# One quad of rows gets its whole prelu from ScalarE and VectorE in an attention-pooling kernel

### What does this kernel compute?

```python
def _L0_rec_ref(transformer_out, candidate, mask, W1, b1, a, W2, b2):
    cand_exp = jnp.broadcast_to(candidate[:, None, :], transformer_out.shape)
    att_input = jnp.concatenate([transformer_out, cand_exp, transformer_out * cand_exp], axis=-1)
    h = att_input @ W1 + b1                 # (512, 200, 384) @ (384, 128)
    h = jnp.where(h >= 0, h, a * h)         # prelu, a = 0.25
    scores = (h @ W2 + b2)[..., 0]
    scores = jnp.where(mask, scores, -jnp.inf)
    weights = jax.nn.softmax(scores, axis=-1)
    return jnp.einsum('bt,btd->bd', weights, transformer_out)
```

### Which lines change?

Rows 52 to 55 (quad 13) no longer have dots on x. ScalarE makes `relu(size*h)` for them, with `size = |1-a|` as its scale and a scaled bias; VectorE adds `slope*h` to each pair from the PSUM bank, in place; the dot of the result uses weights of its own. Seven small GpSimd operations prepare the constants. The bank of such a pair is free only when VectorE is done. The order of all else stays.

```diff
+            def prepare_whole():
+                nc.gpsimd.tensor_scalar(one_less_a[:, :], of("a"), -1.0, 1.0, ALU.mult, ALU.add).then_inc(whole_step, 1)
+                nc.gpsimd.tensor_scalar(twice[:, :], of("a"), 1.0, 2.0, ALU.is_le, ALU.mult).then_inc(whole_step, 1)
...
+                nc.gpsimd.tensor_tensor(whole_bias[:, :, :], seconds,
+                                        size[:, :].unsqueeze(2).to_broadcast([P, len(WHOLE_QUADS), QUAD]), ALU.mult
+                                        ).then_inc(whole_ready, 1)
+
             nc.gpsimd.memset(x_weights[:, :], 0.0).then_inc(columns_zeroed, 1)
             nc.gpsimd.memset(relu_weights[:, :], 0.0).then_inc(columns_zeroed, 1)
+            nc.gpsimd.memset(whole_weights[:, :], 0.0).then_inc(columns_zeroed, 1)
...
             mask_low_for(0)
+            prepare_whole()
             pool.wait_ge(const_ready, 1)
             mask_add_for(0)
             build_w(POOL_QUADS[3])
...
                     act.wait_ge(h_ready, pair + 1)
+                    if pair == WHOLE_PAIRS[0]:
+                        act.wait_ge(whole_ready, 1)
                     for row in range(pair * PAIR, (pair + 1) * PAIR):
+                        if row in WHOLE_ROWS:
+                            at, i = divmod(WHOLE_ROWS.index(row), QUAD)
+                            done = nc.scalar.activation(relu[:, row, :], hidden_of(row), ACT.Relu,
+                                                        bias=whole_bias[:, at, i:i + 1], scale=size[:, :])
+                            continue
...
+            def make_whole(quad):
+                for pair in range(quad * QUAD_PAIRS, (quad + 1) * QUAD_PAIRS):
+                    rows = slice(pair * PAIR, (pair + 1) * PAIR)
+                    dve.wait_ge(relu_ready, pair + 1)
+                    nc.vector.scalar_tensor_tensor(
+                        relu[:, rows, :], hidden_bank(pair)[:, 0:PAIR * TOKENS].rearrange("p (r t) -> p r t", r=PAIR),
+                        slope[:, :], relu[:, rows, :], ALU.mult, ALU.add).then_inc(made_whole, 1)
...
             for k in range(SPREAD_GROUPS):
                 mask_and_max(k)
                 cut(k)
+                if k == SPREAD_GROUPS - 1:
+                    make_whole(WHOLE_QUADS[0])
                 invert_totals(2 * k)
                 weighted_sums(2 * k)
...
+                    if pair - H_BANKS in WHOLE_PAIRS:
+                        pe.wait_ge(made_whole, WHOLE_PAIRS.index(pair - H_BANKS) + 1)
...
                     pe.wait_ge(relu_ready, (GROUP_START[k] + r + 1) * QUAD_PAIRS)
+                    weights = relu_weights
+                    if GROUP_START[k] + r in WHOLE_QUADS:
+                        pe.wait_ge(made_whole, (WHOLE_QUADS.index(GROUP_START[k] + r) + 1) * QUAD_PAIRS)
+                        weights = whole_weights
...
             hidden(14)
-            x_dots(3, range(3))
+            x_dots(3, (0, 2))
             relu_dots(3, range(3))
             spread_half(5)
```

More of the change, by code:

```diff
@@ L48 @@
 W_HALF = TOKENS + 1
+WHOLE_QUADS = [13]
+WHOLE_PAIRS = [quad * 2 + i for quad in WHOLE_QUADS for i in range(2)]
+WHOLE_ROWS = [quad * QUAD + i for quad in WHOLE_QUADS for i in range(QUAD)]
 WARM_UPS = 10
@@ L103, in build @@
         w2_lin = sb("w2_lin", [P, 1])
+        whole_weights = sb("whole_weights", [P, PLACES * (USED + 1)])
+        one_less_a, twice, sign = sb("one_less_a", [P, 1]), sb("twice", [P, 1]), sb("sign", [P, 1])
+        slope, size = sb("slope", [P, 1]), sb("size", [P, 1])
+        whole_bias = sb("whole_bias", [P, len(WHOLE_QUADS), QUAD])
         wx = sb("wx", [P, 2])
@@ L163, in dot_weights, with relu_dot_weights @@
             return x_weights[:, row * USED:(row + 1) * USED]
-        def relu_dot_weights(place):
-            return relu_weights[:, place * USED:(place + 1) * USED]
+        def relu_dot_weights(weights, place):
+            return weights[:, place * USED:(place + 1) * USED]
         def slots_of(k):
@@ L195, in build @@
         w2_scaled, w2_placed = sem("w2_scaled"), sem("w2_placed")
+        whole_step, whole_ready, made_whole = sem("whole_step"), sem("whole_ready"), sem("made_whole")
         const_summed, const_ready = sem("const_summed"), sem("const_ready")
@@ L251, in build_w @@
                                         ALU.add).then_inc(pool_built, 1)
+            def prepare_whole():
+                nc.gpsimd.tensor_scalar(one_less_a[:, :], of("a"), -1.0, 1.0, ALU.mult, ALU.add).then_inc(whole_step, 1)
+                nc.gpsimd.tensor_scalar(twice[:, :], of("a"), 1.0, 2.0, ALU.is_le, ALU.mult).then_inc(whole_step, 1)
+                pool.wait_ge(whole_step, 2)
+                nc.gpsimd.tensor_scalar(sign[:, :], twice[:, :], 1.0, -1.0, ALU.mult, ALU.add).then_inc(whole_step, 1)
+                pool.wait_ge(whole_step, 3)
+                nc.gpsimd.tensor_tensor(size[:, :], one_less_a[:, :], sign[:, :], ALU.mult).then_inc(whole_step, 1)
+                nc.gpsimd.tensor_tensor(slope[:, :], of("a"), sign[:, :], ALU.mult).then_inc(whole_step, 1)
+                own = whole_weights[:, :].rearrange("p (r s) -> p r s", s=USED + 1)[:, :, 0:USED:PLACES]
+                nc.gpsimd.tensor_tensor(own, of("w2").unsqueeze(2).to_broadcast([P, PLACES, PARTS]),
+                                        sign[:, :].unsqueeze(2).to_broadcast([P, PLACES, PARTS]), ALU.mult
+                                        ).then_inc(whole_step, 1)
+                pool.wait_ge(whole_step, 6)
+                pool.wait_ge(bias_ready, 1)
+                blocks = slice(WHOLE_QUADS[0] // PLACES, BLOCKS)
+                seconds = bias[:, :].rearrange("p (j r) -> p j r", r=BLOCK_ROWS)[:, blocks, QUAD:2 * QUAD]
+                nc.gpsimd.tensor_tensor(whole_bias[:, :, :], seconds,
+                                        size[:, :].unsqueeze(2).to_broadcast([P, len(WHOLE_QUADS), QUAD]), ALU.mult
+                                        ).then_inc(whole_ready, 1)
             nc.gpsimd.memset(x_weights[:, :], 0.0).then_inc(columns_zeroed, 1)
             nc.gpsimd.memset(relu_weights[:, :], 0.0).then_inc(columns_zeroed, 1)
+            nc.gpsimd.memset(whole_weights[:, :], 0.0).then_inc(columns_zeroed, 1)
             pool.wait_ge(first_loaded, 16)
@@ L522, in x_dots @@
                     pe.wait_ge(bias_ready, 1)
-                elif quads.start == 0:
+                elif 0 in quads:
                     pe.wait_ge(max_ready, k)
@@ L538, in relu_dots @@
                     pe.wait_ge(relu_ready, (GROUP_START[k] + r + 1) * QUAD_PAIRS)
+                    weights = relu_weights
+                    if GROUP_START[k] + r in WHOLE_QUADS:
+                        pe.wait_ge(made_whole, (WHOLE_QUADS.index(GROUP_START[k] + r) + 1) * QUAD_PAIRS)
+                        weights = whole_weights
                     for g in range(QUAD):
-                        done = nc.tensor.matmul(scores(k, g), relu_dot_weights(place_of(k, r)),
+                        done = nc.tensor.matmul(scores(k, g), relu_dot_weights(weights, place_of(k, r)),
                                                 relu[:, row_of(k, r, g), :],
```

### What does the profiler show before the change?

How to read it: one execution, slowest core, us unless ns; L and a number is a source line. 1 busy time by engine, 2 the same in 40 slices (tenths; PEclk the granted TensorE clock), 3 DMA queues, 4 the chain that set the end, 5 groups by cost and what they waited for, 6 DMA issues and landing times.

```text
span 50.4 us, 1496 instructions; the slowest of 8 cores (49.9 to 50.4 us)
## 1 busy us (share of the span) xinstructions
PE 45.0 (89%) x550; PEld 33.1 (66%) x550; DVE 31.0 (61%) x166; ACT 26.6 (53%) x78; POOL 27.5 (54%) x36
## 2 busy tenths in 40 slices
PE   2999619999999999999999999999999999999600
PEld 1335316859875996976679699566988657578300
DVE  3007909999994362967946099497436927975230
ACT  0381000399990499695019969800896903827200
POOL 5209809999439829999991899993069200000000
PEclk9999999999999999999999999999999999999999
DMA  0499799999999999999976888761000000000000
GB/s 0 81 283 132 167 313 293 288 312 319 282 388 355 310 338 345 294 382 315 302 189 183 235 204 224 214 159 54 0 0 0 0 0 0 13 0 8 12 5 2
DMA packets 2770, 8.83 MB, mean 175 GB/s; under 512 B 419, under 2 KB 1452, under 8 KB 2508
## 3 DMA queue, kind: packets, MB, share of 16 engines
q1 hardware_dynamic: 2474, 8.50, 57.3%
q10 hardware_dynamic: 290, 0.24, 2.1%
HBM read 8.71 MB, written 0.03 MB: 173 GB/s over the span
## 4 chain that ended last, share of the span: by engine, by line
PE 78%; DMA 12%; SPq 2%; DVE 1%; issue 1%
PE h_bank L488 41%; DMA x<-x_in 12%; PE s_bank L530 12%; PE s_bank L540 11%; PE w_banks L562 3%; PE w_banks L488 3%; SPq L218 2%; PE h_bank L593 2%; PE h_bank L575 2%; PE s_bank L593 1%; PE w_banks L593 1%; DVE y_turned L418 1%; PE w_banks L511 1%; DVE inv_turned L412 0%; DVE turned L407 0%
## 5 line engine op out<-in xcount | busy, mean ns | idle before, releaser
L488 PE MATMUL h_bank<-x,w_eff 128*128 128x200 f32 x120 | 23.1, 341 | 1.6 <-DMA x<-x_in 1.5
L488 PEld LDWEIGHTS h_bank<-x,w_eff 128*128 128x128 f32 x120 | 19.9, 190 | 4.2 <-issue 2.1
L295 ACT ACTIVATE relu<-h_bank,bias 128x200 f32<-128x200 f32 x60 | 20.4, 435 | 1.5 <-PE h_bank L488 1.4
L399 DVE CUSTOM_DVE_ANT_0 product<-w_banks,x 128x200 f32<-128x200 f32 x48 | 13.9, 355 | 0.0
L245 POOL TENSOR_TENSOR w_eff<-first 128x512 f32<-128x512 f32 x10 | 10.4, 1041 | 5.8 <-DVE parts L380 3.7
L249 POOL TENSOR_TENSOR w_eff<-w_eff,first 128x512 f32<-128x512 f32 x10 | 12.7, 1273 | 0.8
L353 DVE SCALAR_TENSOR_TENSOR w_eff<-first,w_banks 128x128 f32<-128x128 f32 x24 | 6.6, 337 | 2.7 <-ACT w_banks L326 2.7
L530 PE MATMUL s_bank<-x,x_weights 128*12 128x200 f32 x128 | 6.6, 334 | 0.0
L540 PE MATMUL s_bank<-relu,relu_weights 128*12 128x200 f32 x128 | 6.4, 333 | 0.0
L308 ACT ACTIVATE exps<-neg_score,neg_max 128x200 f32<-128x200 f32 x3 | 1.4, 463 | 7.7 <-DVE neg_max L369 7.7
L540 PEld LDWEIGHTS s_bank<-relu,relu_weights 128*12 128x12 f32 x128 | 3.6, 93 | 1.6
(11 more groups left out here) (49 smaller groups left out, 28.5 us busy)
## 6 DMA issues: line engine op xcount, KB each, us to landing
x<-x_in SPq DMA_DIRECT2D x2, 1600.0 KB, 17.4
x_tok<-x_tok_in SPq DMA_DIRECT2D x2, 884.0 KB
x<-x_in SPq DMA_DIRECT2D x4, 400.0 KB, 8.2
x<-x_in SPq DMA_DIRECT2D x1, 800.0 KB, 10.5
x<-x_in SPq DMA_DIRECT2D x3, 200.0 KB, 6.2
x<-x_in SPq DMA_DIRECT2D x2, 100.0 KB, 2.7
first<-first_in ACTq DMA_DIRECT2D x1, 160.0 KB, 2.9
mask<-mask_in SPq DMA_DIRECT2D x1, 100.0 KB, 8.0
```

What stands on the lines that cost most here:

```text
L295: done = nc.scalar.activation(relu[:, row, :], hidden_of(row), ACT.Relu, bias=bias[:, row:row + 1])
L399: done = nc.vector.tensor_tensor_reduce(product[:, r * QUAD + g, :], places[:, r, g, 0:TOKENS], x[:, row, :], scale=1.0, scalar=0.0, op0=A ...
L488: done = nc.tensor.matmul(hidden_of(row), w_eff[:, row, :], x[:, row, :], start=True, stop=True)
```

### How long did it take before?

| what | value |
|---|---|
| time, median of 3 (lowest, highest) | 52.54 us (52.28, 52.71) |
| time of the profiled execution, its span on the slowest core | 52.56 us, 50.4 us |
| PE busy | 45.0 us, 89% |
| DVE, ACT, POOL busy | 31.0, 26.6, 27.5 us |
| granted TensorE clock, 34 to 50.4 us | 1.00 |
| chain that ended last: PE, DMA, DVE | 78%, 12%, 1% |
| PE waits over 0.2 us in the whole span | x 1.5, zeros 0.9, turned 0.3 us |
| PE busy in 34 to 46 us | 12.0 us of 12.0 |
| DVE weight build, 128x128 (L353), mean | 337 ns |
| ACT relu, 128x200 (L295), mean of one | 435 ns |
| POOL operation on 128x1 (L258), on 128x12 (L262) | 0.19 us, 0.22 us |
| POOL idle ahead of its first `mask_add` (L240) | 1.51 us |

### What was predicted before the run?

TensorE was taken to bound the kernel where the change acts; of 0.38 us saved in its dots, 0.15 to 0.2 us was to remain after waiting for VectorE's last sum, giving 52.4 us, range 52.0 to 52.85.

### What happened to the run time?

New time over old: 1.0123, so slower.

The kernel takes 53.09 us after the change, against 52.49 us for the kernel before in the same comparison: a ratio of 1.0123, 95% interval 1.008 to 1.0165. The forecast was 52.4 us, between 52.0 and 52.85. In some executions of either kernel some cores show a lower granted clock and the time is up to 6 us longer; the ratios and the means here are those of the others.

What follows compares the result with a forecast made beforehand.

Steps and rivals of the forecast that it cites:

- TensorE bounds this part: From 34.9 us to its last sums the chain is almost all TensorE's own work, without waits from 34.9 to 44.8 us.
- four rows' dots on x are worth 0.38 to 0.4 us: TensorE's stream: 24 dot instructions take 1.21 us; removing 8 of them, on the chain, saves 0.38 to 0.4 us.
- VectorE's operation on a pair takes 0.68 us: Two VectorE operations on 400 columns, ahead of its reciprocal at 38.27 us, estimated at 0.68 us each.
- ScalarE's relus keep their length: ScalarE's eight relus, run from 35.94 to 38.59 us before the change, take no longer with it.
- it was to miss this wait narrowly: TensorE's instructions for quad 14's second pair, from about 38.8 us, just miss the new wait on their bank.
- 0.15 to 0.2 had been forecast: Gain left of 0.38 us: the spread ends near 41.95 to 42.0 us, against 42.09.
- what is left of the 0.38 us: Five spread products wait for VectorE's last weighted sum, ending about 41.75 us, so some 0.15 to 0.2 us remains.
- GpSimd's small operations fill time in which it waits: Seven GpSimd operations of 0.2 us each fill its 1.51 us wait for row constants; any excess has slack before quad 7.
- The strongest way to the slower side: If a VectorE operation takes 1 us, sums end 0.6 us later and the kernel takes 52.9 us; slower: chance 0.10.
- the two stalls: TensorE stalls at quad 14 and again at the spread if a VectorE operation takes 1 us rather than 0.68.

### Why was the prediction wrong?

The change made the kernel 1.2% slower (53.09 against 52.49 us) where 52.4 us and no difference of note had been forecast. The main cause, and over half of the loss, lies outside the span that the profile shows: device time less the longest core's span rose from 2.11 to 2.44 us, 0.33 us. What brought this is the presence of the change's added instructions, not their work: the streams of the engines other than TensorE grew from 343 to 355 instructions, and the last two of the twelve were enough, also when they did nothing of use. The other 0.22 us lie in the last part of the kernel, from quad 12's hidden layer to the last operation, which took 13.34 us in place of 13.12, since ScalarE's scaled relus were longer than assumed. Together that is 0.55 us of the 0.60 us between the medians. With the 0.22 us alone the time would have been near 52.7 us, inside the stated range; the time outside the span took it beyond.

Point by point:

- That TensorE bounds this part and that four rows' dots on x are worth 0.38 to 0.4 us on the chain: right in kind, and 0.34 us in size. With the dots gone and VectorE's new operations left out as well, the last part took 12.78 us.
- That VectorE's operation on a pair takes 0.68 us: it took 0.63. The cost of 1.26 ns a column, worked out from operations on 128 and 201 columns, held to 400.
- That ScalarE's relus keep their length: this is the step that failed inside the span. A relu of 200 columns took 432 ns with a constant as its scale and 531 ns with a column of SBUF, 99 ns more. Four of them in a row made ScalarE 0.33 us later (1.75 us in place of 1.42). VectorE's first pair operation ended at 38.68 us, not at 38.6, and TensorE stood 0.14 us ahead of quad 14's second pair, which takes that bank; it was to miss this wait narrowly, with an arrival near 38.8 us read from its products, but its weight loads are there about 0.65 us after the quad's first, near 38.6. VectorE's second pair operation ended at 39.50 us, not at 39.3, so its sums came later too, and the last five products of TensorE's spread of the exponentials, which wait for the last of these sums, began at 41.91 us. With a constant 0.75 as the scale and nothing else changed, the last part took 13.00 us: 0.12 us less than before, where 0.15 to 0.2 had been forecast. The Trainium skill, page "ScalarE: Activation LUTs", section "What ACT_TABLE_LOAD costs", says that each such column given as an operand adds about 93 ns to an activation; the traces of this case agree nearly, with 99.
- That what is left of the 0.38 us is set by VectorE's last sum ahead of the spread: right, and more so than forecast. With the dots put back the last part took the same 13.34 us and the kernel the same time (1.0128 times the kernel before, against 1.0123). TensorE arrives 0.35 us later and waits that much less.
- That GpSimd's small operations fill time in which it waits: right. Its first mask came at 14.74 us against 14.72 on the slowest cores, and with the preparation alone added the last part stayed at 13.12 us.
- The strongest way to the slower side named the two stalls that did occur, but from a VectorE operation of 1 us; it was ScalarE that was late. That its 52.9 us lies near the measured 53.09 is luck: it has the whole loss inside the span.
- The step that failed outside the span, and the larger one: the prediction put a change of the time outside the span at nothing, without a reason; it carried what it expected in the span over to the device time. The runs showed 0.33 us in its place. Two memsets of one column, added to the kernel that has all of the change but VectorE's pair operations, in time in which VectorE is idle, took the outside time from 2.15 to 2.44 us and the kernel from 0.5% faster than the kernel before to level with it, and brought an 8,192-byte instruction packet 2.2 us behind the last instruction. That packet is there, on 6 to 8 of the cores, in the profiled executions of all six kernels with 355 instructions and in none of the five with 343 to 353. Nothing that those instructions compute matters: the change with two others of VectorE's moved to GpSimd, 355 again, has it as well, and neither one wait more in TensorE's stream of the kernel before nor one less in that of the change made a difference outside the span.

The Trainium skill, page "Runtime: NRT & Kernel Launch", section "Instruction fetch mechanics", says that instructions are refilled in blocks while an engine runs and that the cost of crossing into a new block is mostly hidden. Inside the span the trace agrees: on core 0 of the kernel before, instruction packets of 16,384 bytes start at 34.1 and 43.3 us, and TensorE is busy for all of 34 to 46 us. The time behind the last instruction is another matter: 0.3 us more goes together with the late packet, and that is measured, not explained.

What stays open is the mechanism. The packet and the longer time come and go together, but the execution can't have waited for the packet to land: in the profiled executions of all six kernels that have it, it landed 2.65 to 2.77 us behind the last instruction of the slowest core, and device time is only 2.40 to 2.53 us longer than that core's span, so it had ended by then even if it began with the first instruction. So the packet is a sign of what happens there, and its cause and that of the time may be one. Which engine's stream it belongs to isn't shown. The length of one engine's stream alone doesn't decide: in the traces the packet comes with 181 instructions of VectorE and 56 of GpSimd and with 179 and 58, but not with 181 and 47 or with 179 and 56. That their sum decides, with a border at 354 or 355, fits all eleven kernels and was right ahead of the run with the two memsets; what lies behind this rule isn't shown. The two memsets added to the kernel before made the outside time 0.32 us shorter (1.79 us, no packet), which the count does not explain. And six of the 50 executions of kernels with 355 instructions had less outside time, 2.08 to 2.30 us; they have no trace, but three of the 48 profiled cores of these kernels lack the packet too.

### What carries over to other kernels?

Compare device time less the longest span before and after a change, not spans alone: where that difference moves, ask the trace for what lies behind the last instruction, and count the instructions: here two idle ones cost 0.3 us of 52 in one kernel and gave 0.3 us in another. When work is moved to an engine that seems to have room, price each operand: a scale read from SBUF cost 99 ns an activation, and four of them in a row, ahead of a wait, cost 0.34 us, all that eight products were worth. What a shortened stream is worth is the time to its next wait: here, with the dots put back, nothing changed, since a sum of VectorE ended that wait.

### What did the runs show of the hardware?

- A relu on 128x200 from PSUM took 432 ns with a constant scale and 531 ns with a column of SBUF as its scale, both with a column as their bias.
- A VectorE operation on 128x400 with one operand in PSUM took 633 ns.
- Device time less the longest core's span is nearly constant for one kernel (2.06 to 2.18 us in 16 compared executions of the kernel before) but its mean takes steps between kernels: 1.79, 2.11 to 2.15, and 2.44 to 2.52 us. The highest step goes with an instruction packet that starts 2.2 us behind the last instruction and lands after the device time has ended.
- Two idle memsets made one kernel 0.56% faster (interval 0.23% to 0.88%) and another 0.5% slower than it was without them (1.0007 against 0.9953 of the kernel before; the 0.29 us stand in the time outside the span).
